# Maxima of two attentions subtracted by selector products on TensorE, the mask added there, loads in one queue, another order of stages

## What was changed

- Layer 0: the maxima are negated and put in `mx` by VectorE alone; one transpose (`turn0`) turns the 128 x 128 of them, and ScalarE copies it to `mt`. The scores are not copied or turned: `keyed_scores` multiplies keys by queries again, the other way round, and `less_maxima` adds the negated maximum to each column in the same PSUM banks. It does so by a product whose weights are one column of the identity, broadcast to 128 columns, a selector of one row of `mt`.
- Layer 3: the mask is added in PSUM by a product of `both` (a row of two identities) with the mask, ahead of the score products. ScalarE copies the scores to SBUF, VectorE takes the negated maxima of the copy, TensorE turns the copy as before, and selector products of 64 columns of weights add the maxima. Neither VectorE nor GpSimd subtracts.
- `max_scores` of layer 0, first half, goes over four row groups in turn and no longer over two.
- The first context tile and the weights "keys" are loaded by the queue of the other loads, behind "first"; before, ScalarE's queue had them.
- The order of the stages is another on every engine, and the products of zeros are 26 and not 43.

```diff
-    return [(f"{name}{layer}", p) for name, ps in (("max", 2), ("exp", 2), ("value", 2), ("out", 1)) for p in range(ps)]
+    return [(f"{name}{layer}", p) for name, ps in (("max", 2), ("turn", 1), ("exp", 2), ("value", 2), ("out", 1)) for p in range(ps)]
...
     "PE": (
-        "AAAAaWAaAAAAAaaAAAAAaAAAaBaBWaBBaBaBaABBBaBBBBBBaBBBBBBBBBaaBBBaaBBBBBBBaBBBBWbBBKbbbKbKbbbbabCbbbbb"
-        "CbbCCbbbbbbkbbCbCbCbbbCbbbCbkCbbbbkbCcCcccCcCcCccCccccCbccCcccc"
+        "AAAAWAaAAaAAAAaaAAWAAAAAaAaaBaBaBaBBaaBBABBaBBBBBBaBBBBBBBBBaaBBBaBaBBBBBaBWBBBBbBKbbKbbKbbbbbCbbbbb"
+        "CbbCCbbbbbabbCkbbCBCbbbCbbbbbCkCbbbbkbCcCcccCCcCcCccCccccCbCccccccc"
     ),
...
 WARM = {
-    ("cturn", 0, 1): 6, ("cv", 0, 0): 4, ("gnorm", 3, 0): 1, ("gturn", 0, 0): 3, ("l2k", 0, 1): 1, ("mix2", 1, 0): 4,
-    ("norm0", 0, 1): 2, ("out1", 0, 1): 4, ("q3", 0, 1): 2, ("scan", 5, 1): 10, ("scan", 6, 0): 4, ("sum", 0, 0): 1,
-    ("vx", 1, 1): 1,
+    ("l2k", 0, 1): 2, ("norm2", 0, 0): 3, ("pv", 0, 0): 2, ("q3", 0, 1): 1, ("ruk", 0, 0): 1, ("scan", 6, 1): 8,
+    ("sum", 2, 0): 2, ("value0", 1, 1): 4, ("xturn", 0, 0): 3,
...
         heads = w("q0")[:, 0:2 * P].rearrange("p (a n) -> p a n", a=2)
+        both = w("q0")[:, 2 * P:3 * P]
...
+        mt = [[x[:, 1, 0:P] for x in layer] for layer in rc]
...
             load_weights(sp, "first")
+            load_context(0)
+            load_weights(sp, "keys")
             load_keep(0)
             load_weights(sp, "values")
...
-            sp.dma_start(w("q0")[:, 0:2 * P], heads_d).then_inc(ld_heads, 16)
+            sp.dma_start(w("q0")[:, 0:3 * P], heads_d).then_inc(ld_heads, 16)
...
             def max_scores(layer, a, p, t):
 
                 four = score_banks(layer)
+                if layer == 0 and p == 0:
+                    for i in range(2):
+                        for k in range(2):
+                            for r in range(4):
+                                last = into(four[r][:, (2 * i + k) * P:(2 * i + k + 1) * P], qz[t][group(r), k, i, :, :],
+                                            kT[t][group(r), k, i, :], i + k == 0, i + k == 2)
+                                if i and k and r % 2:
+                                    last.then_inc(a_ps, 1)
+                    return
                 for j in range(2):
                     if p == 1:
-                        pe.wait_ge(*((s_ok[0], 2 * a + j + 1) if layer == 0 else (a_rd, t * 4 + j + 1)))
+                        pe.wait_ge(*((a_mx, 4 * a + j + 1) if layer == 0 else (s_ok[0], 2 * t + j + 1)))
+                    if layer:
+                        for e in range(2):
+                            half = slice(S * e, S * e + S)
+                            into(four[2 * j + e][:, :], both[half, :], m3[t][half, 2 * p:2 * p + 2, :].unsqueeze(2).broadcast_to([S, 2, 4, S]), True, False)
                     for i in range(2):
                         b = 2 * p + i
                         for k in range(2 - layer):
@@ -566,23 +580,60 @@
                                                 kT[t][group(r), k, b, :], i + k == 0, i + k == 2)
                                 else:
                                     last = into(four[r][:, 256 * i:256 * i + 256], q3T[t][group(r), b, :, :].rearrange("p k s -> p (k s)"),
-                                                kz3[t][group(r), b, :, :], i == 0, i == 1)
+                                                kz3[t][group(r), b, :, :], False, i == 1)
                     last.then_inc(a_ps, 1)
 
-            def turn_scores(layer, a, p, t):
-
-                four = score_banks(layer)
+            def turn_maxima(layer, a, t):
+
+                k = SLOT[f"turn{layer}", 0, t]
+                if k >= FIRST_FREE:
+                    pe.wait_ge(*spare(k))
+                pe.wait_ge(a_mx, 4 * a + 4)
+                nc.tensor.transpose(bank(k)[:, 0:P], mx[:, :, :].rearrange("p r g -> p (r g)"), ident).then_inc(full(k)[0], 1)
+
+            def less_maxima(four, layer, p, t):
+
+                for j in range(4):
+                    for r in range(4):
+                        c = 32 * r + 4 * p + j
+                        last = into(four[r][:, j * P:(j + 1) * P], ident[group(r), c:c + 1].broadcast_to([32, P]), mt[layer][t][group(r), :],
+                                    False, j == 3)
+                        if j == 3 and r % 2:
+                            last.then_inc(e_ps, 1)
+
+            def keyed_scores(a, p, t):
+
+                four = score_banks(0)
+                if p == 0:
+                    pe.wait_ge(*read(SLOT["turn0", 0, t]))
+                else:
+                    pe.wait_ge(e_sb, 4 * a + 2)
+                for j in range(4):
+                    for r in range(4):
+                        into(four[r][:, j * P:(j + 1) * P], kT[t][group(r), j % 2, 2 * p + j // 2, :], qz[t][group(r), j % 2, 2 * p + j // 2, :, :],
+                             j == 0, False)
+                less_maxima(four, 0, p, t)
+
+            def turned_scores(a, p, t):
+
+                four = score_banks(1)
+                if p == 0:
+                    pe.wait_ge(*read(SLOT["turn1", 0, t]))
                 for j in range(2):
-                    pe.wait_ge(s_ok[p], 2 * a + j + 1)
+                    pe.wait_ge(s_ok[1], 2 * t + j + 1)
                     if p == 1:
                         pe.wait_ge(e_sb, 4 * a + j + 1)
-                    elif layer == 0:
-                        pe.wait_ge(s_ok[1], 2 * a + j + 1)
-                    else:
-                        pe.wait_ge(a_rd, t * 4 + 2 + j + 1)
-                    for r in (2 * j, 2 * j + 1):
+                    pair = (2 * j, 2 * j + 1)
+                    for r in pair:
                         for k in range(4):
-                            last = nc.tensor.transpose(four[r][:, k * P:(k + 1) * P], pt[layer][t][p][:, r, k * P:(k + 1) * P], ident)
+                            mm(four[r][:, k * P:(k + 1) * P], pt[1][t][p][:, r, k * P:(k + 1) * P], ident, start=(k == 0), stop=False,
+                               is_transpose=True, skip_group_check=True)
+                    for k in range(4):
+                        for v in range(2):
+                            for r in pair:
+                                c = 32 * r + 8 * p + 2 * k + v
+                                last = into(four[r][64 * v:64 * v + 64, k * P:(k + 1) * P], ident[group(r), c:c + 1].broadcast_to([32, 64]),
+                                            mt[1][t][group(r), :], False, k == 3)
                     last.then_inc(e_ps, 1)
...
+                elif name == "turn0":
+                    turn_maxima(0, TURN[0, t], t)
                 elif name == "exp0":
-                    turn_scores(0, TURN[0, t], i, t)
+                    keyed_scores(TURN[0, t], i, t)
...
+                        pe.wait_ge(m3_ok, t + 1)
...
+                elif name == "turn1":
+                    turn_maxima(1, TURN[1, t], t)
                 elif name == "exp1":
-                    turn_scores(1, TURN[1, t], i, t)
+                    turned_scores(TURN[1, t], i, t)
...
+                elif name == "turn0":
+                    k = SLOT[name, i, t]
+                    act.wait_ge(*full(k))
+                    A(mt[0][t], bank(k)[:, 0:P], ACT.Copy).then_inc(read(k)[0], 2)
...
+                elif name == "max1":
+                    if i:
+                        act.wait_ge(v3_ok, t + 1)
+                    for j in range(2):
+                        pair = slice(2 * j, 2 * j + 2)
+                        act.wait_ge(a_ps, 4 * TURN[1, t] + 2 * i + j + 1)
+                        A(pt[1][t][i][:, pair, :], scores(1)[:, pair, :], ACT.Copy).then_inc(s_ok[i], 1)
+                elif name == "turn1":
+                    k = SLOT[name, i, t]
+                    act.wait_ge(*full(k))
+                    A(mt[1][t], bank(k)[:, 0:P], ACT.Copy).then_inc(read(k)[0], 2)
...
-            act.dma_start(hT[0][:, :, :, :], h_d[:, :, bass.ds(0, NB), :]).then_inc(ld_h[0], 16)
-            load_weights(act, "keys")
...
-                elif name == "max1":
-                    a = TURN[1, t]
-                    for j in [j for j in range(2) if (1, i, j) in POOL_SUBTRACTS]:
-                        pool.wait_ge(a_mx, 4 * a + 2 * i + j + 1)
-                        less = pt[1][t][i][:, 2 * j:2 * j + 2, :].rearrange("p r (g s) -> p r g s", s=S)
-                        greatest = mx[:, 2 * j:2 * j + 2, 8 * i:8 * i + 8].unsqueeze(3).broadcast_to([P, 2, 8, S])
-                        G.tensor_tensor(less, less, greatest, ALU.subtract).then_inc(s_ok[i], 1)
...
+            G.memset(mx[:, :, :], 0.0)
...
             def maxima(layer, a, p, t):
 
                 g = 4 if layer == 0 else 8
-                if layer == 1 and p == 0:
-                    dve.wait_ge(m3_ok, t + 1)
                 for j in range(2):
                     pair = slice(2 * j, 2 * j + 2)
-                    src, less = scores(layer)[:, pair, :], pt[layer][t][p][:, pair, :]
```

(53 more changed lines are left out.)

## The computation

```python
# layer 0: queries of x; keys and values of ctx and x together (128 positions), 16 heads of 16
q = x @ q_w + q_b
kv = concat([ctx, x]) @ kv_w + kv_b
p = softmax(q k^T / 4 + key_mask)            # a row per (head, query), 128 keys
a = rmsnorm(p v @ out_w + out_b + x) ...     # then an MLP 256 -> 1024 -> 256
# layer 1: a time-mixing block: layer norms, five mixes, a recurrence over 64 positions, a gated FFN
# layer 2: one-head attention to 64 context rows, softmax over 64, + 0.1 scale
# layer 3: 32 query heads of 8, 8 key/value heads shared by 4 query heads each, 64 keys
s = (q k^T) / sqrt(8) + mask[b, 1, q, k]
x = softmax(s) v @ Wo + bo + x
out = layernorm(x) * gamma + beta
```

## The kernel as it stood

| | |
|---|---|
| median of three runs | 244.57 us |
| the profiled execution | 245.08 us |
| its span on the slowest core | 243.2 us (238.2 to 243.2 over the cores) |
| TensorE products busy | 213.9 us, 88% |
| VectorE busy | 156.2 us, 64% |
| ScalarE busy | 80.8 us, 33% |
| GpSimd busy | 66.4 us, 27% |
| VectorE subtractions of maxima, L1266 | 9.8 us (x8) and 2.5 us (x2) |
| VectorE maxima, L1261 | 9.7 us (x8) and 9.8 us (x8) |
| GpSimd subtractions of maxima, L1218 | 11.4 us (x6) |

### Profiler output for the unedited kernel

One profiled execution on the slowest core, in us unless ns is written; L12 is line 12 of the kernel. 1 busy time (PEld: TensorE's weight loads), 2 busy tenths in 40 slices (PEclk: granted clock), 3 DMA queues, 4 the chain that ended last, 5 costly groups with the idle time before them and its releaser, 6 DMA issues. The chain is left out here.

```text
span 243.2 us, 4346 instructions; the slowest of 8 cores (238.2 to 243.2 us)
## 1 busy us (share of the span) xinstructions
PE 213.9 (88%) x1750; PEld 164.3 (68%) x1750; DVE 156.2 (64%) x319; ACT 80.8 (33%) x182; POOL 66.4 (27%) x75
## 2 busy tenths in 40 slices
PE   7199989889969999999998999989985699959990
PEld 6158766778857778768786588856653487636780
DVE  1203956476365922978578748998648983769875
ACT  2041448353084056231014256321324038110600
POOL 8000041300021152466213322466203430217302
PEclk9679999999999999999999999999999589975897
DMA  5999995000031000000000000000000000000001
GB/s 112 194 302 356 307 322 156 3 3 3 0 106 69 3 0 0 3 0 0 0 3 3 0 0 3 0 3 0 1 3 0 1 0 3 0 3 0 22 24 43
DMA packets 5236, 12.45 MB, mean 51 GB/s; under 512 B 2272, under 2 KB 3168, under 8 KB 4704
## 3 DMA queue, kind: packets, MB, share of 16 engines
q1 hardware_dynamic: 4800, 11.32, 14.8%
q10 hardware_dynamic: 416, 0.85, 1.9%
HBM read 11.64 MB, written 0.52 MB: 50 GB/s over the span
## 5 line engine op out<-in xcount | busy, mean ns | idle before, releaser
L526 PE MATMUL pw<-region,wb 128*128 128x256 f32 x96 | 24.8, 408 | 2.4 <-DVE region L1308 2.4
L1205 POOL TENSOR_TENSOR region<-region 128x512 f32<-128x512 f32 x16 | 20.3, 1271 | 21.8 <-DVE region L1455 21.8
L526 PEld LDWEIGHTS pw<-region,wb 128*128 128x128 f32 x96 | 18.5, 201 | 7.6 <-DVE region L1308 3.1
L552 PE MATMUL pw<-region 128*32 128x64 f32 (+2 forms) x448 | 19.6, 278 | 2.7 <-DVE region L1254 1.8
L520 PE MATMUL pw<-idle 128*128 128x256 f32 x86 | 21.1, 386 | 0.0
L552 PEld LDWEIGHTS pw<-region 128*32 128x32 f32 (+1 forms) x448 | 15.4, 148 | 7.1 <-DVE region L1254 3.1
L1455 DVE TENSOR_TENSOR_SCAN region<-pw,region 128x256 f32<-128x256 f32 x32 | 20.0, 671 | 0.0
L1271 DVE RECIPROCAL region<-pw 128x256 f32<-128x256 f32 x8 | 14.0, 1753 | 7.7 <-PE pw L552 7.7
L520 PEld LDWEIGHTS pw<-idle 128*128 128x128 f32 x86 | 15.7, 189 | 3.6 <-issue 1.6
L585 PE MATMUL pw<-wa,region 128*128 128x128 f32 x128 | 16.9, 285 | 1.0 <-ACT region L990 0.6
L585 PEld LDWEIGHTS pw<-wa,region 128*128 128x128 f32 x128 | 15.2, 148 | 3.2 <-issue 2.6
(11 more groups left out here) (176 smaller groups left out, 386.8 us busy)
## 6 DMA issues: line engine op xcount, KB each, us to landing
wb<-in_wb SPq DMA_DIRECT2D x1, 2240.0 KB, 17.0
wb<-in_wb SPq DMA_DIRECT2D x1, 2112.0 KB, 22.9
wb<-in_wb SPq DMA_DIRECT2D x1, 1152.0 KB, 25.1
region<-in_nat SPq DMA_DIRECT2D x1, 1024.0 KB, 4.8
wa<-in_wa SPq DMA_DIRECT2D x1, 824.0 KB, 11.9
rows<-in_rows SPq DMA_DIRECT2D x1, 640.0 KB, 12.9
hT<-in_h ACTq DMA_DIRECT2D x1, 512.0 KB, 10.1
region<-in_x SPq DMA_DIRECT2D x2, 256.0 KB, 17.4
```

The lines of the kernel that those rows point to most:

```text
L526: last = mm(out[:, m, :], weight(k)[:, m * P:(m + 1) * P], rhs(k), start=(k == 0), stop=(k == 1))
L552: return mm(out, lhs, rhs, start=first, stop=last, skip_group_check=True)
L1205: G.tensor_tensor(ab[t][i % 4][:, :, :, :], st[t][i % 2][:, :, :, :], r, ALU.mult).then_inc(pd_ok[t], 1)
```

## Forecast, written ahead of the run

TensorE was taken to bound the middle, with VectorE pacing the late stretches. From 244.6 us, +3 for TensorE's sum, -6 of late idle time and -2.5 for the earlier context gave 239.0 us, range 232 to 247.

## Measured

New time over old: 1.0298, so slower.

The changed kernel takes 251.92 us (median of four runs) against 244.49 us for the kernel before on the same chips: a ratio of 1.0298, with a 95% interval of 1.0246 to 1.035. It is slower by about 7.3 us.

The account below looks back on a forecast made before the run.

Parts of the forecast that it names:

- What bounds the kernel: TensorE bounds the middle; nearly all its idle time lies before its first load and in two late stretches VectorE paces.
- The relief of VectorE in layer 3: Late stretches with the second attention: of TensorE's 13 us idle time, some 6 us should go.
- Layer 3's new products: Second attention, on TensorE: 128 selector products 7.2 us, 16 mask products about 7 us; with the turns 14.5 us more.
- Layer 0, put at 3 us cheaper: First attention, on TensorE: 64 transposes (8.4 us) go, scores and selectors add 7.2 us, the reordered first half saves 1.8.
- 17 fillers fewer: On TensorE: 17 of 43 products of zeros go, each two records of about 246 ns, taking 8.4 us off its sum.
- The context earlier: At the start: the context, now second in one queue, should land 2 to 3 us earlier.
- The strongest way to the other side: Selectors and repeated scores cost 112 ns each, adding some 14 us on TensorE: about 250 us; slower by over 1%: 0.15.

## Afterwards

### Why the prediction was wrong

The forecast was 239 us, faster; the kernel takes 251.9 us, 3% slower than the 244.5 us of before. **The main cause is TensorE's new work in layer 3: 128 selector products and 16 mask products, 17.8 us of busy time, on an engine whose idle time there shrank by only 5.2 us** (from 15.9 to 10.7 us between the group norm of tile 1 and the end, on the slowest core). Without the selectors alone the changed kernel is at 0.9928 of the time before instead of 1.0298, 9.0 us faster for 8.8 us of busy time. Without both it is at 0.9811. The layer-3 part put alone into the kernel before takes 253.44 us, a ratio of 1.0373. The second cause is layer 0, whose stretch grew by 3.7 us.

The steps of the forecast that failed are not the same list. By stretch, in us, with the forecast's terms put where their work lies (means of eight cores; the fillers, products of zeros, by their busy time on the slowest core):

| stretch | forecast | measured |
|---|---|---|
| start, to the first copy of q0 | -2.5 | -1.6 |
| layer 0: from there to the first gate of tile 0 | -1.3 (layer 0 -3, fillers +1.7) | +3.7 |
| from there to the group norm of tile 1 | -4.5 (fillers) | -0.9 |
| layer 3: from there to the end | +3.2 (products +14.5, relief of VectorE -6, fillers -5.3) | +4.7 |

So the two steps that failed most are layer 0, which was to get cheaper and got dearer (5.0 us), and the fillers, whose busy time was taken as time won (3.6 us in the third row alone). That layer 3 comes near is luck in part. Its products were put 4.9 us too low, and what made up for that was not in the sum: TensorE's other products there took 4.7 us less (busy time rose by 9.4 us, and not by 19.4 less 5.3), at a mean granted clock of 0.95 to 1.00 where it had been 0.78 to 0.92.

Point by point:

- **What bounds the kernel: right, and not carried through.** That TensorE bounds the middle and that VectorE paces the late stretches was so, though "nearly all" of TensorE's idle time did not lie where the forecast put it: the 5.4, 5.3 and 7.9 us that it named are 18.6 of 29.3 us, and 4.5 us lay in layer 0's stretch. Once VectorE was relieved, TensorE bound the late stretches too (between 180 and 200 us it was 19.09 of 20 us busy, where it was 14.66). The selector products were then paid in full (9.0 us came back for 8.8 us), the mask products not (4.1 us for 9.0 us). The sum should have been drawn up again for that state.
- **The relief of VectorE in layer 3, put at 6 us: about right.** With the mask and selector products left out, the time from the group norm of tile 1 to the end, in which layer 3 lies, is 64.5 us against 70.7 (means of eight cores), 6.2 us less, though fewer fillers (0.6 against 5.9 us of busy time there) may have a share in it. With layer 3 put back and the new order and fillers kept it is 72.1 us, so that the relief is 7.6 us by that comparison, in an order that does not suit the old layer 3. TensorE's idle time in that part fell by 5.2 us in the changed kernel.
- **Layer 3's new products, put at 14.5 us: mis-sized.** Busy time grew by 19.4 us: mask products 9.0 (0.56 us each, where 0.43 was assumed), selectors 8.8 (69 ns each, where 56 was assumed), scores 8.1 to 9.1, turns about 0.6. For the mask and selector products, 17.8 us, 10.9 us became time: the same part takes 75.4 us in the changed kernel and 64.5 us without them. Most of the rest is tile 0's mask products: with all mask products left out only 4.1 us came back, none of it in tile 0's attention. There TensorE then waited 4.4 us for VectorE, and the next 24 records took 7.7 us instead of 5.6 us, at a granted clock of 0.71 instead of 1.00.
- **Layer 0, put at 3 us cheaper: wrong.** In busy time the trade is even (scores 7.2 to 10.5, where the forecast came to 9.0; selectors 4.3, where it had 3.6; turns 0.6, not in its term; transposes 16.9 to 8.7). In time it costs: in the old order the layer-0 part alone takes 256.41 us, 1.0443 of the kernel before, since the second half of the scores waits for ScalarE's exponentials of the whole first half (4.8 us over both tiles) and the clock then falls. This wait was not in the forecast. The new order hides most of it, and the stretch is 3.7 us longer instead of 11.1; 1.7 us more of fillers stand in it too (4.7 against 3.0). What of the 3.7 us is layer 0's new form, what is fillers, and what another order could still hide is open.
- **17 fillers fewer, put at 8.4 us: wrong in kind.** Their busy time fell by 8.0 us. Between the first gate of tile 0 and the group norm of tile 1, 12.3 us of them became 7.8, and that part shortened by 0.9 us (by 0.4 on the slowest core). There TensorE's waits grew by 1.7 us, and its other products took 2.4 us more: behind a wait of 1.35 us, sixteen records of 256 columns took 5.29 us (granted clock 0.69) that had taken 3.72 us. So a filler taken out left in part a wait and in part a slower clock. No run took fillers out alone, and the order changed with them, so this reading is argued from the two traces. It was the largest gain in the sum, and without it the forecast would have been about 247.5 us, slower.
- **The context earlier, put at 2 to 3 us: right in kind, 1.6 us in size** (the first copy of q0 starts at 10.4 us and not 12.0, mean of eight cores). TensorE's wait for the context was 4.1 us on the slowest core, 5.4 before.
- **The strongest way to the other side** was that four row groups don't overlap better than two. They do: sixteen layer-0 products took about 1.0 us, 63 ns each, against 103 ns in pairs at full clock (1.65 us for sixteen) and 112 ns in pairs on average. So the time of about 250 us named there was near, but not for that reason.

On that last point the Trainium skill, page "TensorE: Matmul & The Clock Gate", section "Measured speedup vs the span model", gives 3.07 times for four products of 32 rows and 512 columns side by side. Here a full product of 256 columns takes about 0.5 us (eight records in 1.99 us), so half of that, 0.25 us, is my estimate for 128 columns alone, and 63 ns is about four times as fast; the trace decides for this size.

The parts alone cost 9.1 us (layer 3) and 10.8 us (layer 0) in the order of before, 19.9 us together, and the whole change with its new order, fillers and loads only 7.3. Less 1.6 us for the loads, the new order with its fillers is thus worth some 11 us (worked out, not run by itself); it was a needed part, and not a cause. It is fitted to the new layer 3: with layer 3 put back and the new order kept, the kernel stays 1.3% slower than before.

### What to carry to other kernels

Before moving work from a less busy engine to the busiest one, ask how long the busiest one would still wait once the other is relieved: only about that much is free (here the selectors, 8.8 us of products, cost 9.0 us of time). Do not count the busy time of filler work, or of any work beside a wait, as time won by its removal: 4.5 us fewer of fillers gave 0.9 us, and 9.0 us of mask products 4.1 us, as waits and a lower granted clock took their place. And judge a new form of a step by what it waits for, not by its products alone: layer 0's products were as cheap as the transposes, but needed a whole half of the exponentials and not a pair.

### What the runs showed of the hardware

- Products of 128 columns on 32 rows of weights: 103 ns each when two row groups take turns (sixteen in 1.65 us), about 63 ns when four do (sixteen in 1.0 us). Products of 32 rows and 64 columns of weights, two row groups and two column halves at a time: 64 ns each (sixteen in 1.03 us). Products of 64 rows and 512 columns, two at a time: 0.53 us each (two in 1.06 us). A transpose of 128 columns adds 0.13 us.
- Short waits cost more than their length. Before, waits of 0.93, 1.43 and 0.38 us for ScalarE and VectorE in the last part were followed by a granted clock of 0.61 (222 to 228 us), and eight records of 256 columns from 221.07 us on took 3.78 us; after, the same eight took 1.99 us. With only the mask products left out of the changed kernel, waits of 2.62 and 1.80 us came in and the clock behind them was 0.71 instead of 1.00. The clock's levels are 2.4 and 1.2 GHz. The added products kept the clock up (mean 0.980 on the slowest core, 0.945 before, 0.944 without the mask products) and the kernel was slower all the same, so a better granted clock is no sign of a better kernel. The Trainium skill's page "TensorE: Matmul & The Clock Gate", section "What's actually happening", describes the slow level as the default that activity lifts; the trace agrees, as in the kernel before, behind TensorE's wait of 5.4 us for the context, the granted clock was 0.50, the lower level, from 11.5 to 14.5 us, and 0.95 from 14.5 to 20 us.
